# A megakernel's two interleaved scans: the GRU's VectorE operations reordered around the arguments of the other scan

## The chip, the cores and the metric

One core of one Trainium2 chip runs the whole program. The metric is the device time of one execution in microseconds (us), lower is better; "ns" marks the few numbers below a microsecond. The engines are called as in the profile: PE is TensorE (PEld its weight loads), DVE is VectorE, ACT is ScalarE, POOL is GpSimd, and SP is SyncE, which issues the DMAs.

## What is computed

An adaLN-like block over x of shape 4 x 256 x 256. Its four parts run one behind another in the data:

```python
x = x + attn(cond_scan(cond, cond, x))          # FitzHugh-Nagumo scan, 256 steps, then causal attention
x = x + ffn(gru_scan(cond, x))                  # GRU over the new x, 256 steps, then routed experts
```

The first scan takes four Runge-Kutta stages a step. Each evaluates a derivative at an argument (q, p):

```python
i_couple = tanh(q) @ coupling.T
dq = q - q**3 / 3 - p + drive + i_couple + bias
dp = EPSILON * (q + ALPHA - BETA * p)
```

and the arguments of stages 1 to 3 and the next state are the state plus a multiple of these. The GRU step is

```python
r = sigmoid(i_r + h_r);  z = sigmoid(i_z + h_z);  n = tanh(i_n + r * h_n)     # h_* = h @ W_hh, i_* = x @ W_ih
h = (1 - z) * n + z * h
```

Attention has 16 heads and is causal, so its queries come in four blocks of 32 time steps for each of 4 batches, 8 blocks in all, each as soon as the first scan has made it; the GRU in turn starts as soon as attention has made its inputs.

## The kernel before, in words

The function `pipeline` does both scans and the attention in one software pipeline; `moe` (the experts) follows it and is not touched. Time is cut in steps u (one step of the first scan each, u = 0 to 255) and each step in four stages k = 4u + s, s = 0 to 3. The GRU runs LAG = 73 steps behind, at v = u - 73, so it starts at u = 73 and goes on alone from u = 256 to 328. Attention heads begin at u = 33, a new one every 8 stages, and each head's pieces are spread over fixed stages (`attention(k)` on each engine). From the fifth block of queries on, a head has two chunks of keys instead of one (u = 161 on).

Each engine runs its own hand-ordered list, and semaphores are all that binds them. The loop that everything hangs on goes, once in a stage:

- DVE writes the **argument** q of stage s ("argument", L593 issues it, the row reads `U<-bank,U` or, for the next step's state, `U<-bank,pair`). Below, A0 is the argument of stage 0 (the new state), and A1, A2, A3 those of the stages 1 to 3.
- ACT takes its tanh in f16 (L509), and behind it again in f32 (L520, only for a correction).
- PE multiplies by the coupling matrix (L265, four matmuls `bank<-T,C_hi`), ahead of whatever other work it has in that stage.
- DVE adds the product to what it prepared meanwhile: a square (L586), the linear part (L578 `pair<-...`), the cubic (L590) and their sum, here called the **base** of the next argument (`U<-pair`; in stage 3 `pair<-pair`). Only then can the next argument be written.

A DVE operation that reads what the one before wrote waits for a semaphore (`after(...)`). An instruction carries one wait; a second one stands ahead of it as an instruction of its own.

What the GRU adds to a step before the change, by engine:

- PE in stage 0 (L278): 16 products of the gates r and z with the f16 part of the state, `h_hi` (they wait for h_hi), then 8 with its bf16 remainder `h_lo` (they wait for h_lo). In stage 1: 3 small ones that put the bias in a bank (L420, `bhn`), 8 products of the new state's gate with h_hi and 4 with h_lo. Then the attention's pieces, and in stage 1 the 8 "rest" products of the first scan's correction (L265, `bank<-T,C_lo` and `bank<-rest,C_hi`).
- DVE: `h_hi` (L664) first in stage 0, behind it the linear part, the clamped state `ring<-U` (L671), the square `t1z` (L673), the rest of the linear part (`pair<-ring,pair`), the cubic (L679), the state `hT` (L682), the base, and `h_lo` (L688). `gpre` of r and z (L708, it waits for the products) ends stage 1 behind the base; `late` (L578, it waits for the rest products) and `gru<-gate,bank`, here called rn (L731), stand behind the base of stage 2. In stage 3 come s3 (`pair<-pair,late`), the new gate's gpre, square, y, cubic, w, a1 (L759), the base, a2 (L765), and `slow` (L769, the clamped p of the next step), and only behind these A0.
- ACT: tanh of r and z in stage 2 (L518) between its two tanhs, tanh of the new gate in stage 3 (L525) behind them.
- POOL: the sums of the first scan; S2 (L560) is waited for by s3.

## Time and profile before

| | us |
|---|---|
| median of 3 runs (1555.31 to 1560.11) | 1557.27 |
| the profiled execution, its own time | 1553.37 |
| its span | 1551.6 |
| PE busy in the span | 1300.2 (84%) |
| DVE busy | 1158.4 (75%) |
| ACT busy | 696.4 (45%) |
| POOL busy | 562.5 (36%) |

The profiled execution took 1.8 us more than its span, and 3.9 us less than the median of the runs. The first scan lies between about 12 and 1072 us of the span, the heads start at 143 us and the GRU at 311 us; the GRU's last 73 steps end at about 1292 us, and the experts follow. Busy times are unions of spans: an engine whose instructions overlap in its pipeline, as PE's and DVE's do here, can be near 100% and still have issue slots free.

### The profile page before, as it was taken

The page shows a single profiled execution, that of the slowest core. Times are in us where ns is not written, and L with a number is a line of the kernel's source. Part 1 is how long each engine was busy: PE and PEld are TensorE (multiplying, and loading weights), DVE is VectorE, ACT ScalarE, POOL GpSimd, SP SyncE. Part 2 cuts the span into 40 slices and gives each one's busy share as a digit, 9 for nine tenths or more (in the row PEclk, how much of TensorE's full clock was granted, in tenths as well). Part 3 has the DMA queues.
Part 4 walks back from the last instruction along what each step waited for, and adds up shares of the span by engine and source line. Part 5 has one row for each costly group of instructions (what it writes and reads, how often), then busy time and mean ns, then how long its engine had stood idle before and what let it go on. Part 6 is the DMA issues. An engine that isn't in the chain of part 4 may idle for free. (4 is left out here: it accounts for less than half of the span.)

```text
span 1551.6 us, 67139 instructions
## 1 busy us (share of the span) xinstructions
PE 1300.2 (84%) x22706; PEld 1053.9 (68%) x22706; DVE 1158.4 (75%) x9218; ACT 696.4 (45%) x3852; POOL 562.5 (36%) x2385
## 2 busy tenths in 40 slices
PE   2234877799999999999999999999999877798960
PEld 1223655688888788888888888888888775355640
DVE  7998888899989989998998999898333443523323
ACT  2233455555555555555555655565444213112320
POOL 4444444444444444444444444443000000430016
PEclk9999799999999999999999999999999655899985
DMA  5000222222222222222222222222232002116864
GB/s 205 1 2 12 64 79 68 74 80 80 73 71 79 76 69 74 74 76 67 77 80 65 80 69 76 70 74 80 79 91 65 3 2 90 60 55 202 259 184 119
DMA packets 86382, 124.33 MB, mean 80 GB/s; under 512 B 16608, under 2 KB 59424, under 8 KB 85408
## 3 DMA queue, kind: packets, MB, share of 16 engines
q1 hardware_dynamic: 82976, 111.74, 24.0%
q0 software_dynamic: 3072, 8.39, 1.7%
q8 instruction: 179, 2.93, 0.8%
q14 instruction: 155, 1.27, 0.3%
HBM read 98.05 MB, written 13.63 MB: 72 GB/s over the span
## 5 line engine op out<-in xcount | busy, mean ns | idle before, releaser
L509 ACT ACTIVATE T<-U 128x8 f16<-128x8 f32 x1024 | 214.2, 209 | 482.4 <-DVE U L578 481.8
L265 PE MATMUL bank<-T,C_hi 128*128 128x4 f16 (+1 forms) x4096 | 267.8, 173 | 148.0 <-ACT T L509 141.1
L265 PEld LDWEIGHTS bank<-T,C_hi 128*128 128x128 f16 x4096 | 188.7, 99 | 237.8 <-ACT T L509 191.7
L278 PE MATMUL bank<-h_hi,Whh_lo 128*128 128x64 f16 (+1 forms) x3072 | 252.3, 189 | 23.9 <-DVE h_hi L664 23.9
L278 PE MATMUL bank<-h_hi,Whh_hi 128*128 128x64 f16 (+1 forms) x3072 | 252.7, 189 | 0.0
L278 PEld LDWEIGHTS bank<-h_hi,Whh_lo 128*128 128x128 bf16 x3072 | 204.1, 98 | 29.2 <-DVE h_hi L664 29.1
L278 PEld LDWEIGHTS bank<-h_hi,Whh_hi 128*128 128x128 f16 x3072 | 205.5, 98 | 0.4
L520 ACT ACTIVATE T<-U 128x8 f32<-128x8 f32 x1024 | 197.1, 192 | 0.0
L278 PE MATMUL bank<-h_lo,Whh_hi 128*128 128x64 bf16 (+1 forms) x3072 | 174.9, 189 | 1.8 <-DVE h_lo L688 1.7
L578 DVE SCALAR_TENSOR_TENSOR U<-pair 128x16 f32<-128x16 f32 x768 | 134.4, 175 | 20.5
L586 DVE SCALAR_TENSOR_TENSOR t<-U 128x8 f32<-128x8 f32 x768 | 135.3, 176 | 18.3 <-DVE U L578 0.6
L578 DVE SCALAR_TENSOR_TENSOR U<-bank,U 128x8 f32<-128x8 f32 x768 | 124.5, 162 | 16.4 <-PE bank L265 8.4
L590 DVE SCALAR_TENSOR_TENSOR pair<-t,U 128x16 f32<-128x16 f32 x768 | 133.6, 174 | 0.1
L278 PEld LDWEIGHTS bank<-h_lo,Whh_hi 128*128 128x128 f16 x3072 | 126.0, 98 | 5.6 <-DVE h_lo L688 3.3
L535 POOL TENSOR_TENSOR left<-T 128x32 f32<-128x32 f32 x257 | 66.8, 260 | 172.7 <-ACT T L520 163.9
L558 POOL TENSOR_TENSOR S<-pair,U 128x16 f32<-128x16 f32 x256 | 57.5, 225 | 181.5 <-DVE U L578 181.5
L731 DVE SCALAR_TENSOR_TENSOR gru<-gate,bank 128x8 f32<-128x8 f32 x256 | 40.3, 158 | 96.8 <-PE bank L278 86.1
L543 POOL TENSOR_TENSOR ring<-ring 128x8 f32<-128x8 f32 x256 | 52.3, 204 | 137.1 <-DVE ring L671 137.1
L326 PE MATMUL bank<-qT,wbuf 128*128 128x128 f32 x512 | 91.7, 303 | 0.0
L334 PE MATMUL bank<-wbuf,qT 128*128 128x128 f32 x512 | 89.1, 298 | 0.0
L295 PE MATMUL bank<-qT,wbuf 128*128 128x128 f32 x512 | 89.1, 298 | 0.0
L375 PE MATMUL bank<-atT,wo 128*128 128x128 f32 x512 | 88.9, 296 | 0.0
(199 smaller groups left out, 3461.3 us busy)
## 6 DMA issues: line engine op xcount, KB each, us to landing
wbuf<-in_wqkv SPq DMA_DIRECT2D x128, 384.0 KB, 3.4
wo<-in_wo SPq DMA_DIRECT2D x128, 128.0 KB, 2.2
wgu<-in_wgu SPq DMA_DIRECT2D x32, 352.0 KB, 4.1
V<-vrow SPq DMA_DIRECT2D x512, 16.0 KB, 2.4
wdn<-in_wdn SPq DMA_DIRECT2D x32, 176.0 KB
x_exchange<-V SPq DMA_DIRECT2D x4, 1024.0 KB, 14.3
xe<-x_exchange SPq DMA_DIRECT2D x32, 128.0 KB, 2.6
y_exchange<-y SPq DMA_DIRECT2D x32, 128.0 KB, 3.8
```

Source lines behind the costliest of these rows:

```text
L265: last = mm(copies[:, :, B * mo:B * mo + B], w[:, k, P * mo:P * mo + P], x[:, B * k:B * k + B].unsqueeze(1).broadcast_to((P, r, B)), start ...
L278: last = mm(copies[:, :, at + B * mo:at + B * mo + B], w[:, k, D * g + P * mo:D * g + P * mo + P], x[:, B * k:B * k + B].unsqueeze(1).broa ...
L295: last = mm(psA[:, 0:ROWS], m.wbuf[G % 2][:, 0, h, :], m.qT[j % 2][:, h, :, :], start=(h == 0), stop=(h == DH - 1))
L326: last = mm(k_bank, m.wbuf[G % 2][:, 1, h, :], m.qT[j % 2][:, h, :, :], start=(h == 0), stop=(h == DH - 1), skip_group_check=True)
L334: last = mm(psA[:, 2 * ROWS:2 * ROWS + HD], m.qT[j % 2][:, h, :, :], m.wbuf[G % 2][:, 2, h, :], start=(h == 0), stop=(h == DH - 1))
L375: last = mm(psE[:, ROWS * mo:ROWS * mo + ROWS], m.wo[G % 2][:, P * mo:P * mo + P], m.atT[:], start=(G % NH == 0 and mo == 0), stop=(G % NH ...
L509: f(m.T16[u % 2][:, SLOT[s], :], m.U[:, s, 0, :], ACT.Tanh).then_inc(t16_ready, 1)
L520: full = f(m.T32[u % 2][:, SLOT[s], :], m.U[:, s, 0, :], ACT.Tanh)
L535: tt(m.left[:], m.T32[(u + 1) % 2][:], m.T16[(u + 1) % 2][:], ALU.subtract).then_inc(left_ready, 1)
L578: return stt(out=out, in0=in0, scalar=scalar, in1=in1, op0=ALU.mult, op1=ALU.add)
L586: return step(stt(out=m.t1[:, 0, :], in0=V, scalar=-1.0 / 3.0, in1=V, op0=ALU.mult, op1=ALU.mult))
L590: return step(stt(out=m.t2[:], in0=m.t1[:], scalar=1.0, in1=both(V), op0=ALU.add, op1=ALU.mult))
```

## The change

On DVE, while both scans run:

- `slow` and a2 move from ahead of A0 to behind it. So does h_hi: it now comes in stage 0 behind the clamped state, the linear part and the square.
- h_lo moves from ahead of A1 to behind it (`state_rest`).
- gpre of r and z moves from the end of stage 1, ahead of A2, into stage 2, between the linear part and the cubic.
- `late` moves from behind the base of stage 2 to ahead of it, and rn from ahead of A3 into stage 3, behind s3.
- the new gate's gpre moves from ahead of the square of stage 3 to between y and the cubic.

On PE, while the first scan runs (u < T), the 3 bias products and the 8 products of the new gate with h_hi move from stage 1 into stage 0, and the 8 products of r and z with h_lo from stage 0 into stage 1. For u >= T the order on PE stays. No instruction computes something else, and their number stays the same.

```diff
+            def new_hi(v, wide):
+                for piece in range(3):
+                    mm(nb[:, 0:S8], m.ident16[:], m.bhn16[:, piece, :], start=(piece == 0), stop=False, skip_group_check=True)
+                gates(sides(nb[:, 0:wide * S8], wide), ((0, 2),), [m.Whh_lo, m.Whh_hi], m.h_hi, False, False)
+
...
                     gates(side, ((0, 0), (S8, 1)), [m.Whh_lo, m.Whh_hi], m.h_hi, not opened(v), False)
-                    pe.wait_ge(h_lo_ready, v + 1)
-                    gates(side, ((0, 0), (S8, 1)), [m.Whh_hi], m.h_lo, False, True).then_inc(rz_done, 1)
+                    if u < T:
+                        new_hi(v, wide)
+                    else:
+                        pe.wait_ge(h_lo_ready, v + 1)
+                        gates(side, ((0, 0), (S8, 1)), [m.Whh_hi], m.h_lo, False, True).then_inc(rz_done, 1)
                 if v is not None and s == 1:
-                    side = sides(nb[:, 0:wide * S8], wide)
-                    for piece in range(3):
-                        mm(nb[:, 0:S8], m.ident16[:], m.bhn16[:, piece, :], start=(piece == 0), stop=False, skip_group_check=True)
-                    gates(side, ((0, 2),), [m.Whh_lo, m.Whh_hi], m.h_hi, False, False)
-                    gates(side, ((0, 2),), [m.Whh_hi], m.h_lo, False, True).then_inc(n_done, 1)
+                    if u < T:
+                        pe.wait_ge(h_lo_ready, v + 1)
+                        gates(sides(rz[:, 0:wide * 2 * S8], wide), ((0, 0), (S8, 1)), [m.Whh_hi], m.h_lo, False, True).then_inc(rz_done, 1)
+                    else:
+                        new_hi(v, wide)
+                    gates(sides(nb[:, 0:wide * S8], wide), ((0, 2),), [m.Whh_hi], m.h_lo, False, True).then_inc(n_done, 1)
...
+                base = 0
+                if u and u <= T:
+                    dve.wait_ge(v_ready, 4 * u + 1)
+                    ts(now[:, STATE, :], U[:, 0, 0, :], CLAMP, -CLAMP, ALU.min, ALU.max).then_inc(state_ready, 1)
+                if fhn:
+                    if u:
+                        after(slow)
+                    w0 = step(fma(m.W[:], both(now[:, SLOW, :]), -DT / 2 * PSCALE, now[:, DRIVE:5:4, :]))
+                    t1 = step(stt(out=m.t1z[:, 0, :], in0=U[:, 0, 0, :], scalar=-1.0 / 3.0, in1=U[:, 0, 0, :], op0=ALU.mult, op1=ALU.mult))
                 if done:
                     after(a2)
                     stt(out=m.h_hi[:], in0=m.a1[:], scalar=0.5, in1=m.a2[:], op0=ALU.mult, op1=ALU.subtract).then_inc(h_hi_ready, 1)
                 if fhn:
-                    if u:
-                        after(slow)
-                    w0 = step(fma(m.W[:], both(now[:, SLOW, :]), -DT / 2 * PSCALE, now[:, DRIVE:5:4, :]))
-                if u and u <= T:
-                    dve.wait_ge(v_ready, 4 * u + 1)
-                    ts(now[:, STATE, :], U[:, 0, 0, :], CLAMP, -CLAMP, ALU.min, ALU.max).then_inc(state_ready, 1)
-                if fhn:
-                    t1 = step(stt(out=m.t1z[:, 0, :], in0=U[:, 0, 0, :], scalar=-1.0 / 3.0, in1=U[:, 0, 0, :], op0=ALU.mult, op1=ALU.mult))
                     after(w0)
                     dve.wait_ge(state_ready, u + 1)
...
+            def state_rest(u):
+                if 0 <= u - 1 - LAG < T:
+                    dve.wait_ge(h_hi_ready, u - LAG + 1)
                     dve.wait_ge(h_full, u - LAG)
                     tt(pair(m.h_lo), hidden(m, u - LAG), pair(m.h_hi), ALU.subtract).then_inc(h_lo_ready, 1)
-                return base
-
...
+                    w = step(fma(m.W[:], both(Us[:, 1, :]), -DT * PSCALE, m.ring[par][:, i, SUM1:5, :]))
                 if gru and not opened(v):
                     dve.wait_ge(rz_done, v + 1)
                     if v % TW == 0:
                         dve.wait_ge(gi_sb, 6 * (v // TW) + 4)
                     tt(m.gpre[:, 0:2, :].rearrange("p g n -> p (g n)"), rz[:, 0:2 * S8], m.gi[v // TW % 2][:, v % TW, 0:2 * S8], ALU.add
                        ).then_inc(gate_pre, 1)
-                return base
-
-            def stage2(u, v):
-                fhn, gru = u < T, v is not None
-                par, i = ring(u)
-                base = late = rn = 0
                 if fhn:
-                    Us = U[:, 2, 0:3:2, :]
-                    dve.wait_ge(v_ready, 4 * u + 3)
-                    t1 = square(Us[:, 0, :])
-                    dve.wait_ge(sums, 5 * u + 2)
-                    w = step(fma(m.W[:], both(Us[:, 1, :]), -DT * PSCALE, m.ring[par][:, i, SUM1:5, :]))
                     t2 = cubic(Us[:, 0, :], t1)
-                    after(t2, w)
-                    base = step(fma(U[:, 3, 1:3, :], m.t2[:], DT, m.W[:]))
                 if fhn or u == T:
                     dve.wait_ge(rest_done, u + 1)
                     late = step(fma(m.late[par][:, i, 0, :], rest, DT / 6, m.drive_6[par][:, i, :]))
-                if gru:
-                    dve.wait_ge(n_done, v + 1)
-                    dve.wait_ge(gate_act, 2 * v + 1)
-                    rn = step(stt(out=m.rn[:], in0=m.gate[:, 0, :], scalar=1.0, in1=nb[:, 0:S8], op0=ALU.add, op1=ALU.mult))
-                return base, late, rn
-
-            def stage3(u, v, late, rn):
+                if fhn:
+                    after(t2, w)
+                    base = step(fma(U[:, 3, 1:3, :], m.t2[:], DT, m.W[:]))
+                return base, late
...
                     s3 = step(fma(m.S3[:], m.S2[:], THIRD, m.late[par][:, i, :, :]))
                 if gru:
+                    dve.wait_ge(n_done, v + 1)
+                    dve.wait_ge(gate_act, 2 * v + 1)
+                    rn = step(stt(out=m.rn[:], in0=m.gate[:, 0, :], scalar=1.0, in1=nb[:, 0:S8], op0=ALU.add, op1=ALU.mult))
+                if fhn:
+                    dve.wait_ge(v_ready, 4 * u + 4)
+                    t1 = square(Us[:, 0, :])
+                    after(s3)
+                    y = step(fma(m.Y[:], both(Us[:, 1, :]), -DT / 6 * PSCALE, m.S3[:]))
+                if gru:
                     after(rn)
                     if v % TW == 0:
                         dve.wait_ge(gi_sb, 6 * (v // TW) + 6)
                     fma(m.gpre[:, 2, :], m.rn[:], 0.5, m.gi[v // TW % 2][:, v % TW, 2 * S8:3 * S8]).then_inc(gate_pre, 1)
                 if fhn:
-                    dve.wait_ge(v_ready, 4 * u + 4)
-                    t1 = square(Us[:, 0, :])
-                    after(s3)
-                    y = step(fma(m.Y[:], both(Us[:, 1, :]), -DT / 6 * PSCALE, m.S3[:]))
                     t2 = cubic(Us[:, 0, :], t1)
                     after(y)
...
                 if fhn:
                     after(t2, w)
                     base = step(fma(m.NX[:], m.t2[:], DT / 6, m.W[:]))
-                if gru:
-                    dve.wait_ge(gate_act, 2 * v + 2)
-                    a2 = step(stt(out=m.a2[:], in0=m.gate[:, 1, :], scalar=1.0, in1=m.gate[:, 2, :], op0=ALU.subtract, op1=ALU.mult))
-                if fhn and u + 1 < T:
-                    after(base)
-                    par, i = ring(u + 1)
-                    slow = step(ts(m.ring[par][:, i, SLOW, :], m.NX[:, 1, :], (CLAMP - PSHIFT) / PSCALE, (-CLAMP - PSHIFT) / PSCALE,
-                                   ALU.min, ALU.max))
-                return base, a2, slow
+                return base
+
+            def new_state_part(v):
+                dve.wait_ge(gate_act, 2 * v + 2)
+                return step(stt(out=m.a2[:], in0=m.gate[:, 1, :], scalar=1.0, in1=m.gate[:, 2, :], op0=ALU.subtract, op1=ALU.mult))
...
-                base = stage1(u, v)
+                state_rest(u)
+                base = stage1(u)
...
                 if u < T:
                     after(base)
                     argument(U[:, 0, 0, :], DT / 6, m.NX[:, 0, :], 4 * u + 3)
+                    if u + 1 < T:
+                        par, i = ring(u + 1)
+                        slow = step(ts(m.ring[par][:, i, SLOW, :], m.NX[:, 1, :], (CLAMP - PSHIFT) / PSCALE, (-CLAMP - PSHIFT) / PSCALE,
+                                       ALU.min, ALU.max))
+                if v is not None:
+                    a2 = new_state_part(v)
```

Two places of the order, in a step with u odd while both scans and the attention run. On DVE, from a1 of one step to the base of the next step's stage 0; before:

```order
L759 SCALAR_TENSOR_TENSOR gru<-gate,hT 128x8
L578 SCALAR_TENSOR_TENSOR pair<-pair 128x16
L765 SCALAR_TENSOR_TENSOR gru<-gate 128x8
L769 TENSOR_SCALAR ring<-pair 128x8
L578 SCALAR_TENSOR_TENSOR U<-bank,pair 128x8
L664 SCALAR_TENSOR_TENSOR h_hi<-gru 128x8
L578 SCALAR_TENSOR_TENSOR pair<-ring 128x16
L671 TENSOR_SCALAR ring<-U 128x8
L673 SCALAR_TENSOR_TENSOR t1z<-U 128x8
L578 SCALAR_TENSOR_TENSOR pair<-ring,pair 128x8
```

and now (the lines of helpers and of moved code have other numbers: L587 is the old L578, L814 the old L769, L781 the old L765, L673 the old L671, L678 the old L673, L681 the old L664, L773 the old L759):

```order
L773 SCALAR_TENSOR_TENSOR gru<-gate,hT 128x8
L587 SCALAR_TENSOR_TENSOR pair<-pair 128x16
L587 SCALAR_TENSOR_TENSOR U<-bank,pair 128x8
L814 TENSOR_SCALAR ring<-pair 128x8
L781 SCALAR_TENSOR_TENSOR gru<-gate 128x8
L673 TENSOR_SCALAR ring<-U 128x8
L587 SCALAR_TENSOR_TENSOR pair<-ring 128x16
L678 SCALAR_TENSOR_TENSOR t1z<-U 128x8
L681 SCALAR_TENSOR_TENSOR h_hi<-gru 128x8
L587 SCALAR_TENSOR_TENSOR pair<-ring,pair 128x8
```

A0 (`U<-bank,pair`) now stands right behind the base; a2 and `slow` follow it, and h_hi has three operations more ahead of it.

On DVE, stage 2 from the linear part to s3 of stage 3; before:

```order
L578 SCALAR_TENSOR_TENSOR pair<-U,ring 128x16
L590 SCALAR_TENSOR_TENSOR pair<-t,U 128x16
L578 SCALAR_TENSOR_TENSOR U<-pair 128x16
L578 SCALAR_TENSOR_TENSOR late<-bank,drive_1 128x8
L731 SCALAR_TENSOR_TENSOR gru<-gate,bank 128x8
L578 SCALAR_TENSOR_TENSOR U<-bank,U 128x8
L578 SCALAR_TENSOR_TENSOR pair<-pair,late 128x16
```

and now:

```order
L587 SCALAR_TENSOR_TENSOR pair<-U,ring 128x16
L731 TENSOR_TENSOR gpre<-bank,gi 128x16
L599 SCALAR_TENSOR_TENSOR pair<-t,U 128x16
L587 SCALAR_TENSOR_TENSOR late<-bank,drive_1 128x8
L587 SCALAR_TENSOR_TENSOR U<-pair 128x16
L587 SCALAR_TENSOR_TENSOR U<-bank,U 128x8
L587 SCALAR_TENSOR_TENSOR pair<-pair,late 128x16
L755 SCALAR_TENSOR_TENSOR gru<-gate,bank 128x8
```

The base `U<-pair` now has gpre (ahead of the cubic) and `late` ahead of it; L731 is gpre here, and was rn before.

On PE, from the products of stage 0 over those of stage 1; before, of the pairs of gate products only the last is shown:

```order
L278 MATMUL bank<-h_hi,Whh_lo 128x16x4
L278 MATMUL bank<-h_hi,Whh_hi 128x16x4
L278 MATMUL bank<-h_lo,Whh_hi 128x16x4 x8
L265 MATMUL bank<-T_1,C_hi 128x4 x4
L420 MATMUL bank<-bhn,ident 128x8 x3
```

and now, from the last of the eight new-gate products on:

```order
L278 MATMUL bank<-h_hi,Whh_hi 128x16x4
L265 MATMUL bank<-T_1,C_hi 128x4 x4
L278 MATMUL bank<-h_lo,Whh_hi 128x16x4 x12
L367 MATMUL bank<-ident,av 128x128
```

Between the coupling products of stages 0 and 1 there are 27 matmuls (16 + 3 + 8) instead of 24, and behind those of stage 1 12 (8 + 4) instead of 15.

## Rows read from the trace of the kernel before

**Rows 1.** Stretches, `L671` alone: stretch us, DVE busy and count, PE clock, DMA share, GB/s

```profile
12.00:143.00 131.00, 5.25 (x32) 1.00 0.09 38
143.00:311.50 168.50, 6.84 (x41) 0.94 0.23 68
311.50:669.50 358.00, 13.94 (x88) 1.00 0.26 76
669.50:1072.00 402.50, 15.27 (x96) 1.00 0.25 73
```

**Rows 2.** Stretches, all engines: stretch us, busy of PE, PEld, DVE, ACT, POOL

```profile
669.50:1072.00 402.50, 397.63 (x8501) 340.95 (x8500) 373.01 (x3347) 238.70 (x1395) 185.20 (x855) 1.00 0.25 73
```

**Rows 3.** Timeline, DVE, step 84, stage 0: start, duration, operation, idle before

```profile
354.16 0.15 DVE L578 SCALAR_TENSOR_TENSOR U<-bank,pair 128x8 f32<-128x8 f32 x1
...
354.66 0.20 DVE L578 SCALAR_TENSOR_TENSOR pair<-ring,pair 128x8 f32<-128x8 f32 x1
...
354.98 0.17 DVE L578 SCALAR_TENSOR_TENSOR U<-pair 128x16 f32<-128x16 f32 x1
...
355.19 0.17 DVE L578 SCALAR_TENSOR_TENSOR U<-bank,U 128x8 f32<-128x8 f32 x1
```

**Rows 4.** Timeline, DVE, step 84, stages 1 and 2

```profile
355.84 0.17 DVE L578 SCALAR_TENSOR_TENSOR U<-pair 128x16 f32<-128x16 f32 x1
355.93 0.17 DVE L708 TENSOR_TENSOR gpre<-bank,gi 128x16 f32<-128x16 f32 x1
...
356.09 0.15 DVE L578 SCALAR_TENSOR_TENSOR U<-bank,U 128x8 f32<-128x8 f32 x1
...
356.68 0.17 DVE L578 SCALAR_TENSOR_TENSOR U<-pair 128x16 f32<-128x16 f32 x1
356.79 0.17 DVE L578 SCALAR_TENSOR_TENSOR late<-bank,drive 128x8 f32<-128x8 f32 x1
...
356.98 0.17 DVE L578 SCALAR_TENSOR_TENSOR U<-bank,U 128x8 f32<-128x8 f32 x1
```

**Rows 5.** Timeline, DVE, step 84, stage 3 up to the next A0

```profile
357.45 0.18 DVE L590 SCALAR_TENSOR_TENSOR pair<-t,U 128x16 f32<-128x16 f32 x1
...
357.77 0.16 DVE L578 SCALAR_TENSOR_TENSOR pair<-pair 128x16 f32<-128x16 f32 x1
357.85 0.15 DVE L765 SCALAR_TENSOR_TENSOR gru<-gate 128x8 f32<-128x8 f32 x1
357.96 0.18 DVE L769 TENSOR_SCALAR ring<-pair 128x8 f32<-128x8 f32 x1
358.06 0.15 DVE L578 SCALAR_TENSOR_TENSOR U<-bank,pair 128x8 f32<-128x8 f32 x1
```

**Rows 6.** Timeline, PE, step 84: first gate product, coupling of stage 1, rest products

```profile
354.73 0.19 PE L278 MATMUL bank<-h_hi,Whh_lo 128*128 128x64 f16 x1
...
355.29 0.42 PE L278 MATMUL bank<-h_lo,Whh_hi 128*128 128x64 bf16 x8
355.65 0.25 PE L265 MATMUL bank<-T,C_hi 128*128 128x4 f16 x4
...
356.47 0.28 PE L265 MATMUL bank<-rest,C_hi 128*128 128x64 bf16 x4
```

**Rows 7.** Timeline, DVE, step 197: nmax ahead of A2

```profile
827.21 0.35 DVE L639 TENSOR_REDUCE nmax<-bank 128x1 f32<-128x192 f32 x1
827.48 0.15 DVE L578 SCALAR_TENSOR_TENSOR U<-bank,U 128x8 f32<-128x8 f32 x1
```

**Rows 8.** Timeline, PE, step 197: the rest products end, coupling of stage 2

```profile
827.66 0.28 PE L265 MATMUL bank<-rest,C_hi 128*128 128x64 bf16 x4
827.93 0.25 PE L265 MATMUL bank<-T,C_hi 128*128 128x4 f16 x4
```

**Rows 9.** Timeline, DVE, step 12 (first scan alone), its last two operations

```profile
65.60 0.19 DVE L769 TENSOR_SCALAR ring<-pair 128x8 f32<-128x8 f32 x1
65.71 0.15 DVE L578 SCALAR_TENSOR_TENSOR U<-bank,pair 128x8 f32<-128x8 f32 x1
```

27 lines of the change are left out of this document (18 added, 9 removed).

## The prediction

> **What bounds the kernel now.** I looked first at the stretches, since the change touches only the time of the two scans. The clamped state L671 runs once in a step, so its count gives the steps of a stretch and their mean length [rows 1]: 131.0 us / 32 = 4.09 us for the first scan alone, 168.5 / 41 = 4.11 with attention beside it, 358.0 / 88 = 4.07 with the GRU too, and 402.5 / 96 = 4.19 in the last part, where the heads have two chunks. PE was granted its full clock in three of them and 0.94 of it in the second. That makes 257 steps; the GRU's tail from 1072 us and the experts behind it keep their order on PE, and on DVE nothing of weight moves there, so I cost them at nothing.
>
> Then the timeline of one typical step of the third stretch, step 84, A0 to A0 from 354.16 to 358.06 = 3.90 us [rows 3, 5]. (The means above are longer by a few steps in 32 that carry a block's extra work.) A stage is a race of two paths from one argument to the next: tanh and products, and the DVE's own chain to the base. The reader should see who ends last: in stage 0 the base starts at 354.98, lasts 0.17, and A1 follows 0.04 later at 355.19 [rows 3], so DVE decides. A2 at 356.09 comes 0.08 after the base's end, behind two GRU and attention operations [rows 4]. A3 at 356.98 stands 0.13 after its base's end, behind `late` and rn [rows 4]; `late` had waited for the rest products on PE, which end at 356.47 + 0.28 = 356.75 [rows 4, 6]. In stage 3 the base ends at 357.93, but A0 comes at 358.06, behind a2 and `slow` [rows 5]. So DVE's chain decides nearly every stage, and PE enters through `late`.
>
> In the last stretch PE is busy 397.6 of 402.5 us and its loads 341.0 [rows 2]. There PE itself sets most stages; what it waits for is the odd steps' stage 2: products of A2 start at 827.93, while the rest products ahead of them, four that begin about 0.03 apart from 827.66, leave it free at 827.78, so PE idles 0.15 us every second step [rows 8]. That wait comes from A2, which is held by the 0.35 us reduction L639 ahead of it: A2 starts 0.27 behind it [rows 7].
>
> **The price of an operation.** On DVE an independent operation starts 0.08 to 0.09 us behind the start of the one ahead (gpre at 355.93 behind a base at 355.84 that takes 0.17), and a dependent one 0.04 behind the end [rows 3, 4]. One moved off the path therefore gives back 0.08 to 0.11, not its duration. The Trainium skill, page "VectorE: DVE Perf Modes", section "The DRAIN you can't avoid", states that the next operation does not start until the pipe is empty, and that the number of operations is what to reduce. By that rule all 35 operations of a step would add up, about 35 x 0.165 = 5.8 us (an estimate from the durations), whatever their order, and the change would be worth 0. These rows show overlapping operations and a step of 3.90 us, so the trace disagrees and the places do matter.
>
> **The change, stage by stage, in the third stretch (step 84 as the model).**
>
> Stage 3: a2 and `slow` leave the path. A0 can follow the base by 0.16 + 0.04 = 0.20 instead of 0.29 [rows 5]: -0.09. rn takes the slot that gpre had ahead of the square: 0. gpre goes between y and the cubic (357.45 now, [rows 5]); a slot is 0.08, of which some 0.03 was waiting for the square anyway: +0.05. Sum -0.04.
>
> Stage 0: behind A0 now stand `slow`, a2, state, linear part, square and h_hi, six slots of 0.08 on average, before the second linear part; it starts about 0.54 to 0.57 behind A0 instead of 0.50 [rows 3], the upper end if its second wait, an instruction of its own, costs 0.03 more. A1 follows as before: +0.03 to +0.06. h_lo behind A1 sits in the time in which the square waits for A1 anyway: 0.
>
> Stage 1: without gpre, A2 follows the base by 0.17 + 0.04 = 0.21 instead of 0.25 in even steps [rows 4]: -0.04. In odd steps the reduction moves up by gpre's slot: -0.08.
>
> Stage 2, the dear part: gpre ahead of the cubic costs +0.06, but what ends last is another: `late` now stands ahead of the base and waits for PE's rest products. On PE, stage 1 has three matmuls less, but starts 0.03 later, because A1 is later: rest ends 0.09 - 0.03 = 0.06 earlier, at about 356.69 (0.42 - 0.19 for seven steps from matmul to matmul is 0.033 each, [rows 6]). Then `late` at 356.73, the base one slot behind at 356.81, and A3 0.21 behind that, 357.02 against 356.98 [rows 4]. Measured from A2, which is earlier by what stage 1 saved, stage 2 is +0.05 in even and +0.08 in odd steps.
>
> Sum: even -0.04 + 0.03 - 0.04 + 0.05 = 0.00, odd -0.04 + 0.03 - 0.08 + 0.08 = -0.01, each up to 0.03 higher. I take +0.01 x 88 = **+0.9 us**.
>
> PE in stage 0 hides the earlier products only just: h_hi now ends 0.46 + 0.16 = 0.62 behind A0, so the gate products start some 0.05 later, at 0.67, where now they start 0.57 behind A0 [rows 3, 6]. 27 of them take 27 x 0.031 to 0.033 = 0.84 to 0.89, up to 1.51 to 1.56. The coupling products of A1 come 355.65 - 355.19 = 0.46 behind A1 [rows 3, 6], so at 1.03 + 0.03 + 0.46 = 1.52. If this cover is gone, every 0.01 counts.
>
> Last stretch: the total of PE's matmuls in two steps stays, and their idle 0.15 goes away only if A2 of the odd step is earlier. The reduction moves up by 0.08, but this step's A1 is late by 0.03 to 0.06 of its own and by what the even step's A3 (there behind rest products that end as late as now, then `late`, base: +0.10, less 0.04 in stage 3) passes on, 0.06. So 0.01 to 0.04 per two steps is lost; I take +0.01 per step x 96 = **+1.0 us**.
>
> First scan alone: `slow` leaves the path. It stands 0.11 ahead of A0 [rows 9] and itself waits 0.03 for the base; without it A0 is 0.07 earlier. Behind A0 it delays the linear part, +0.01. -0.06 x 32 = **-2.0 us**. With attention beside it (41 steps) I count this for the even steps only, since in odd ones the products of stage 3 come out of PE too late for an earlier A0: -0.03 x 41 = **-1.3 us**.
>
> Total -2.0 - 1.3 + 0.9 + 1.0 = -1.4 us. Against the profiled execution's 1553.37 that is 1552.0; the median of the runs stands 3.9 above it, so **1555.9 us**. A change of 0.3% is 4.7 us, about what a measurement of this kernel can tell from none.
>
> **Bounds of what no row shows.** No row shows the new waits. For the second linear part the low end is its old place, 0.50, and the high end the end of h_hi plus a blocked wait, 0.62 + 0.10 = 0.72; I take 0.54 to 0.57, since the state that it waits for is ready long before. For `late` the low end is no cost (-0.065 a step against my sum), the high one +0.04 more.
>
> **The rivals.**
>
> 1. *The stages' costs don't appear, the savings do* (faster). If the rest products end early enough that `late` no longer decides, stage 2 costs 0.065 less in each of 88 steps, -5.7 us, and in the last stretch A2 of the odd steps eats half of PE's idle: -0.04 x 96 = -3.8. 1555.9 - 9.5 = **1546.4 us**. For it: three matmuls fewer ahead of rest. Against: rest products end only 0.04 ahead of `late` today [rows 4, 6]. Chance 0.30.
>
> 2. *PE's stage 0 becomes the bound* (slower). Place: the gate products wait for h_hi, which ends at 0.62 and no longer right behind A0, and with three more of them they push A1's coupling products. It decides from the point where h_hi's end plus 0.05 plus 27 matmuls passes 1.52 behind A0. If h_hi ends at 0.70 (one slot later, or the second wait in the chain as above), the products end at 1.59 to 1.64, +0.08 on A2: +7.0 us over 88 steps, and half that per step in the last stretch, +3.8, less what DVE's slack hides. **1563 to 1567 us**. For it: the cover is thinner than 0.05. Against: h_lo's wait inside stage 0 is gone, which cost PE about 0.04. Chance 0.26.
>
> 3. *PE already sets all stages from 311 us on*, so nothing of DVE's reorder shows: -3.3 alone, **1554.0 us**. For it: PE 397.6 of 402.5 us. Against: rows 3 to 5, where A1 and A0 wait for DVE's own chain. The Trainium skill, page "Perfetto Trace Analysis", section "Identifying the Most-Contended Engine", says that PE's busy share is no good measure and the weight loads' is better: 341.0 of 402.5 = 85% by rows 2, against 99%; the trace's idle 0.15 agrees that PE isn't full. Chance 0.10.
>
> **How the numbers follow.** Forecast 0.34; with rival 3 that makes 0.44 for no change. Faster 0.30, slower 0.26. An error of 0.04 us in each of 184 GRU steps is 7.4 us, so the forecast's own range is 1548.5 to 1563.3. The range reaches from rival 1 to the near part of rival 2: 1546 to 1565.
>
> **What would show it.** In the profile after: A0 0.20 behind its base and `slow` behind A0 (stage 3 right); the second linear part 0.54 to 0.57 behind A0; the base of stage 2 right behind `late`, and `late` just behind the rest products' end; a wait of PE for h_hi in stage 0; PE's idle 0.15 in odd steps kept. Steps of the first stretch should be 0.06 shorter, of the third 3.90 still. I am wrong if the GRU steps move by more than 0.03 either way, and above all if A1's products start later than 0.46 behind A1.

## The result, and the profile after

The change makes the kernel a little faster: 1551.63 us in the median of 20 runs, against 1558.46 us for the kernel before in 20 runs beside them. The ratio is 0.9935 (95%: 0.9912 to 0.9958). That is 0.65% less, outside the 0.3% that the prediction called no change, and the median is 4.3 us below the predicted time. Two of the 20 runs were disturbed; they count in the median and not in the ratio, and without them the means are 1549.2 and, before, 1559.1 us. The ratio is worth some 10 us of 1558.

The profiled execution took 1552.65 us (before 1553.37), so this pair shows nearly nothing of the gain, and one has to see why before reading anything from it. The same view of stretches as [rows 1], for the kernel after; the clamped state is L673 here:

```profile
12.00:140.00 128.00, 5.52 (x32) 1.00 0.10 40
140.00:312.50 172.50, 6.84 (x40) 0.86 0.22 66
312.50:668.00 355.50, 14.35 (x87) 0.99 0.26 77
668.00:1069.00 401.00, 15.62 (x95) 1.00 0.25 73
```

The bounds of a view fall between steps, so I set the stretches from A0 to A0 instead, of u = 1, 33, 73, 160 and 255, and worked them out from the starts of those rows. PE's granted clock stands behind each length:

| stretch (us, clock) | before | after |
|---|---|---|
| first scan alone, u 1 to 33 | 126.8 (1.00) | 123.3 (1.00) |
| with attention, u 33 to 73 | 168.3 (0.94) | 172.8 (0.86) |
| with the GRU, u 73 to 160 | 358.1 (1.00) | 355.5 (0.99) |
| two chunks a head, u 160 to 255 | 402.5 (1.00) | 400.9 (1.00) |
| the GRU's tail | 220.8 (0.82) | 221.4 (0.82) |
| the experts | 259.1 (0.84) | 260.8 (0.83) |

Where the clock was full or nearly so, the scans gained 3.5 + 2.6 + 1.6 = 7.7 us. The 2.6 is too low. In this profile the eight steps from u = 96 on stood at a clock of 0.90 and took 35.2 us, where the kernel before took 33.4 for them at 1.00. In the profile of a repetition of the same kernel (after_again, below) they took 33.0, and the whole stretch 353.3 us at 1.00, 4.8 less than before. At full clock the three stretches therefore gained 3.5 + 4.8 + 1.6 = 9.9 us, most of what the ratio says.

The second stretch lost 4.5 us, and it lost them where PE's clock was low. Its steps that stood at full clock in both profiles can be set beside each other, 13 even and 13 odd ones: in the median the same step is 0.082 shorter in even u, all of it in stage 3, and 0.004 in odd u. The view of all engines by stretches, after:

```profile
223.00:243.00 20.00, 16.63 (x150) 13.95 (x149) 13.57 (x105) 8.04 (x46) 7.20 (x35) 0.56 0.21 61
243.00:263.00 20.00, 17.45 (x184) 14.39 (x185) 14.43 (x116) 8.61 (x50) 7.81 (x37) 0.67 0.21 61
```

and the same 40 us before:

```profile
223.00:243.00 20.00, 15.53 (x194) 11.96 (x194) 17.22 (x131) 9.60 (x56) 8.59 (x41) 0.91 0.27 82
243.00:263.00 20.00, 15.15 (x211) 11.64 (x208) 18.10 (x139) 10.49 (x62) 10.01 (x48) 1.00 0.21 61
```

At a granted clock of 1.00 (2.4 GHz) DVE issues 139 operations in 20 us; at 0.56, near the lower level of 1.2 GHz, it issues 105. In these 40 us the kernel after did 221 of DVE's operations where the one before did 270. This stretch differs from run to run of one kernel, as the section on the hardware shows, so the ratio of many runs is the result, and the profile shows the steps' mechanics only in the stretches at full clock.

**The first scan alone.** The timeline of DVE at the end of step 12, after:

```profile
64.29 0.17 DVE L587 SCALAR_TENSOR_TENSOR pair<-pair 128x16 f32<-128x16 f32 x1
64.50 0.17 DVE L587 SCALAR_TENSOR_TENSOR U<-bank,pair 128x8 f32<-128x8 f32 x1
64.58 0.16 DVE L814 TENSOR_SCALAR ring<-pair 128x8 f32<-128x8 f32 x1
```

A0 starts 0.04 behind the base's end (64.29 + 0.17 = 64.46), and `slow` 0.08 behind A0, where it hides. In [rows 9] it stood ahead of A0. The median step of this stretch went from 3.768 to 3.667 us, nearly all of it in stage 3 (1.071 to 0.974).

**Step 84, with the GRU.** DVE's timeline after, from A0 to A0, 355.75 to 359.61 = 3.86 us, to be read beside [rows 3 to 5]:

```profile
355.75 0.17 DVE L587 SCALAR_TENSOR_TENSOR U<-bank,pair 128x8 f32<-128x8 f32 x1
...
356.21 0.16 DVE L681 SCALAR_TENSOR_TENSOR h_hi<-gru 128x8 f16<-128x8 f32 x1
356.29 0.17 DVE L587 SCALAR_TENSOR_TENSOR pair<-ring,pair 128x8 f32<-128x8 f32 x1
...
356.58 0.18 DVE L587 SCALAR_TENSOR_TENSOR U<-pair 128x16 f32<-128x16 f32 x1
356.79 0.17 DVE L587 SCALAR_TENSOR_TENSOR U<-bank,U 128x8 f32<-128x8 f32 x1
...
357.42 0.17 DVE L587 SCALAR_TENSOR_TENSOR U<-pair 128x16 f32<-128x16 f32 x1
357.51 0.15 DVE L654 RECIPROCAL rsum<-esum 128x1 f32<-128x1 f32 x1
357.63 0.17 DVE L587 SCALAR_TENSOR_TENSOR U<-bank,U 128x8 f32<-128x8 f32 x1
...
358.32 0.17 DVE L587 SCALAR_TENSOR_TENSOR late<-bank,drive 128x8 f32<-128x8 f32 x1
358.40 0.17 DVE L587 SCALAR_TENSOR_TENSOR U<-pair 128x16 f32<-128x16 f32 x1
358.60 0.17 DVE L587 SCALAR_TENSOR_TENSOR U<-bank,U 128x8 f32<-128x8 f32 x1
...
359.42 0.16 DVE L587 SCALAR_TENSOR_TENSOR pair<-pair 128x16 f32<-128x16 f32 x1
359.61 0.17 DVE L587 SCALAR_TENSOR_TENSOR U<-bank,pair 128x8 f32<-128x8 f32 x1
```

PE's timeline of the same step, beside [rows 6]:

```profile
356.43 0.20 PE L278 MATMUL bank<-h_hi,Whh_lo 128*128 128x64 f16 x1
356.93 0.22 PE L397 MATMUL bank<-bhn,ident 128*128 128x8 bf16 x3
357.26 0.25 PE L265 MATMUL bank<-T,C_hi 128*128 128x4 f16 x4
...
358.00 0.28 PE L265 MATMUL bank<-rest,C_hi 128*128 128x64 bf16 x4
```

The reader should see the following. All four arguments stand 0.19 to 0.21 behind the start of their base. Nothing stands between them but, ahead of A2, one operation of the attention (`rsum`), which fits in. `late` starts 0.04 behind the end of the rest products (358.00 + 0.28 = 358.28), the base one slot behind it at 358.40, and so A3 is as late as PE's rest products make it. The second linear part starts 0.54 behind A0, and the gate products 0.68, now 0.06 behind h_hi's end (356.37). The coupling products of A1 come 357.26 - 356.79 = 0.47 behind A1, as before: the 27 products in front of them end just in time.

Step by step it is less noisy. The medians of A-to-A distances over the steps 75 to 127 (those that open a block of 16 left out), even and odd steps apart, in us, here and for the experiments:

| kernel | stage 0 | stage 1 | stage 2 | stage 3 | step |
|---|---|---|---|---|---|
| before | 1.030 / 1.027 | 0.901 / 0.994 | 0.888 / 0.838 | 1.079 / 1.096 | 3.902 / 3.960 |
| after | 1.044 / 1.044 | 0.843 / 0.891 | 0.974 / 0.920 | 1.014 / 1.014 | 3.879 / 3.872 |
| slow_ahead | 1.011 / 1.012 | 0.848 / 0.897 | 0.968 / 0.918 | 1.106 / 1.107 | 3.936 / 3.935 |
| late_behind | 1.044 / 1.044 | 0.850 / 0.899 | 0.896 / 0.886 | 1.016 / 1.020 | 3.808 / 3.848 |
| pe_old | 1.093 / 1.094 | 0.825 / 0.871 | 1.064 / 1.017 | 1.015 / 1.015 | 3.999 / 3.996 |
| slow_only | 1.022 / 1.024 | 0.899 / 0.991 | 0.893 / 0.834 | 1.030 / 1.070 | 3.845 / 3.921 |
| late_ahead | 1.026 / 1.027 | 0.898 / 0.991 | 0.993 / 0.897 | 1.067 / 1.067 | 3.986 / 3.984 |
| pe_old_late_behind | 1.092 / 1.092 | 0.825 / 0.868 | 0.931 / 0.889 | 1.065 / 1.090 | 3.913 / 3.940 |
| gpre_behind | 1.057 / 1.042 | 0.842 / 0.893 | 0.859 / 0.848 | 1.250 / 1.254 | 4.012 / 4.038 |
| slow_rn | 1.025 / 1.025 | 0.900 / 0.993 | 0.855 / 0.814 | 1.065 / 1.125 | 3.847 / 3.954 |
| slow_gpre | 1.025 / 1.025 | 0.863 / 0.912 | 1.053 / 1.043 | 0.987 / 0.989 | 3.929 / 3.970 |

Before against after: stage 3 gives back 0.065 and 0.082, stage 1 0.058 and 0.103, stage 2 costs 0.086 and 0.082, stage 0 costs 0.014 and 0.017.

**The last stretch.** All engines, after, beside [rows 2]; then DVE and PE in step 197, beside [rows 7, 8]:

```profile
668.00:1069.00 401.00, 394.37 (x8502) 340.47 (x8501) 360.83 (x3345) 248.83 (x1395) 183.39 (x855) 1.00 0.25 73
```

```profile
825.93 0.35 DVE L648 TENSOR_REDUCE nmax<-bank 128x1 f32<-128x192 f32 x1
826.20 0.16 DVE L587 SCALAR_TENSOR_TENSOR U<-bank,U 128x8 f32<-128x8 f32 x1
```

```profile
826.40 0.28 PE L265 MATMUL bank<-rest,C_hi 128*128 128x64 bf16 x4
826.65 0.25 PE L265 MATMUL bank<-T,C_hi 128*128 128x4 f16 x4
```

PE does the same 8501 or 8502 matmuls in 1.5 us less. The reduction still holds A2 by 0.27 and A2's products still come 0.45 behind A2. But both have moved up together: over the steps 193 to 254 (block openings left out) the odd steps' stage 1 went from 1.100 to 1.000. The whole step went from 4.044 to 4.107 us in even and from 4.103 to 3.983 in odd steps.

### The profile page after: what moved, and what is told of

Same layout as the page of the kernel before. It is cut to its first block and busy times, and to the rows that moved or that the text cites. A ratio compares the mean times of both kernels' runs of the same rounds, so it can differ in the third digit from the quotient of the medians.

```text
span 1550.9 us, 67395 instructions
## 1 busy us (share of the span) xinstructions
PE 1299.5 (84%) x22706; PEld 1059.8 (68%) x22706; DVE 1127.4 (73%) x9218; ACT 720.8 (46%) x3852; POOL 557.8 (36%) x2385
## 5 line engine op out<-in xcount | busy, mean ns | idle before, releaser
L278 PE MATMUL bank<-h_hi,Whh_lo 128*128 128x64 f16 (+1 forms) x3072 | 244.7, 190 | 28.6 <-DVE h_hi L681 28.2
L278 PE MATMUL bank<-h_hi,Whh_hi 128*128 128x64 f16 (+1 forms) x3072 | 243.4, 189 | 0.0
L587 DVE SCALAR_TENSOR_TENSOR U<-bank,U 128x8 f32<-128x8 f32 x768 | 126.9, 165 | 37.9 <-PE bank L265 12.3
L278 PE MATMUL bank<-h_lo,Whh_hi 128*128 128x64 bf16 (+1 forms) x3072 | 145.0, 189 | 0.0
L587 DVE SCALAR_TENSOR_TENSOR U<-pair 128x16 f32<-128x16 f32 x768 | 134.8, 176 | 11.5
L595 DVE SCALAR_TENSOR_TENSOR t<-U 128x8 f32<-128x8 f32 x768 | 131.3, 171 | 12.7 <-issue 0.9
L544 POOL TENSOR_TENSOR left<-T 128x32 f32<-128x32 f32 x257 | 70.2, 273 | 192.9 <-ACT T L529 183.9
L278 PEld LDWEIGHTS bank<-h_lo,Whh_hi 128*128 128x128 f16 x3072 | 114.7, 98 | 0.0
L326 PE MATMUL bank<-qT,wbuf 128*128 128x128 f32 x512 | 93.5, 307 | 0.0
L295 PE MATMUL bank<-qT,wbuf 128*128 128x128 f32 x512 | 90.7, 302 | 0.0
```

What stands on the lines that cost most here:

```text
L278: last = mm(copies[:, :, at + B * mo:at + B * mo + B], w[:, k, D * g + P * mo:D * g + P * mo + P], x[:, B * k:B * k + B].unsqueeze(1).broa ...
L295: last = mm(psA[:, 0:ROWS], m.wbuf[G % 2][:, 0, h, :], m.qT[j % 2][:, h, :, :], start=(h == 0), stop=(h == DH - 1))
L326: last = mm(k_bank, m.wbuf[G % 2][:, 1, h, :], m.qT[j % 2][:, h, :, :], start=(h == 0), stop=(h == DH - 1), skip_group_check=True)
L544: tt(m.left[:], m.T32[(u + 1) % 2][:], m.T16[(u + 1) % 2][:], ALU.subtract).then_inc(left_ready, 1)
L587: return stt(out=out, in0=in0, scalar=scalar, in1=in1, op0=ALU.mult, op1=ALU.add)
L595: return step(stt(out=m.t1[:, 0, :], in0=V, scalar=-1.0 / 3.0, in1=V, op0=ALU.mult, op1=ALU.mult))
```

## The experiments

Eleven kernels ran, in three groups (the first four of the table, the next four, the last three), each timed in five rounds against the kernel before on the same chip.

| kernel | median us (runs) | ratio to before | 95% |
|---|---|---|---|
| after_again | 1552.72 (12) | 0.9929 | 0.9888 to 0.9970 |
| late_behind | 1548.48 (12) | 0.9913 | 0.9878 to 0.9948 |
| slow_ahead | 1559.71 (12) | 1.0014 | 0.9982 to 1.0046 |
| pe_old | 1567.44 (12) | 1.0035 | 0.9999 to 1.0071 |
| slow_only | 1539.51 (9) | 0.9898 | 0.9867 to 0.9928 |
| late_ahead | 1568.05 (12) | 1.0048 | 1.0020 to 1.0076 |
| gpre_behind | 1574.03 (6) | 1.0104 | 1.0060 to 1.0149 |
| pe_old_late_behind | 1552.74 (12) | 0.9962 | 0.9933 to 0.9991 |
| slow_only_again | 1545.55 (12) | 0.9917 | 0.9880 to 0.9955 |
| slow_rn | 1551.89 (12) | 0.9940 | 0.9905 to 0.9975 |
| slow_gpre | 1558.41 (12) | 0.9996 | 0.9965 to 1.0027 |

The theory from this profile: `slow` behind A0 carries the gain, and of the GRU's moves `late` ahead of the base is the one that costs. The rival: the gain comes from PE's new order or from gpre, and `slow` is worth no more than the 0.04 forecast.

### after_again: the change once more

> The changed kernel as it is, as the measure for the three beside it: 0.9935 of before, some 1548 us. Typical steps as in its profile: 3.667 us for the first scan alone, 3.87 with the GRU, and 4.11 and 3.95 (even and odd u) in the last stretch. Whether its spread of 1538 to 1561 us goes with the granted clock is to be seen from the clocks of these runs.

Measured 0.9929 after 0.9935, and the same steps (3.879 and 3.874). The gain stands. Its second stretch took 178.7 us at a clock of 0.81, still slower than the 172.8, and its third 353.3 us at 1.00.

### slow_ahead: the change with `slow` and a2 ahead of A0 again

```diff
                 base = stage3(u, v, late)
+                if v is not None:
+                    a2 = new_state_part(v)
+                if u + 1 < T:
+                    after(base)
...
+                    slow = step(ts(m.ring[par][:, i, SLOW, :], m.NX[:, 1, :], (CLAMP - PSHIFT) / PSCALE, (-CLAMP - PSHIFT) / PSCALE,
+                                   ALU.min, ALU.max))
                 attention(4 * u + 3)
```

> The changed kernel with a2 and slow ahead of A0 again. Theory (A0 behind the base at once is the main gain): +0.11 in stage 3, back -0.04 or so in stage 0, in which two slots fewer stand ahead of the second linear part; first stretch +0.10 less 0.02, GRU steps +0.06; ratio to before 1.003 to 1.008. Rival (what slow and a2 give in stage 3 is taken back in stage 0, so their place is neutral): ratio 0.992 to 0.996, as the changed kernel.

The ratio is 1.0014: the whole gain is gone. Its table row shows where: stage 3 +0.092, stage 0 -0.033, the rest as in the kernel after. The first scan alone took 126.1 us again, against 126.8 before.

This kernel keeps the clamped state in its new place ahead of the linear part, so that place doesn't carry the gain. It is worth 0.020 a step in the first scan (stage 0 0.989 here, 1.009 before), and the move of `slow` by itself 0.084 there (3.751 to 3.667).

### late_behind: the change with `late` behind the base

```diff
                     t2 = cubic(Us[:, 0, :], t1)
-                if fhn or u == T:
-                    dve.wait_ge(rest_done, u + 1)
-                    late = step(fma(m.late[par][:, i, 0, :], rest, DT / 6, m.drive_6[par][:, i, :]))
                 if fhn:
                     after(t2, w)
                     base = step(fma(U[:, 3, 1:3, :], m.t2[:], DT, m.W[:]))
+                if fhn or u == T:
+                    dve.wait_ge(rest_done, u + 1)
+                    late = step(fma(m.late[par][:, i, 0, :], rest, DT / 6, m.drive_6[par][:, i, :]))
```

> The changed kernel with late behind the base of stage 2 again, nothing else moved. Theory (late's wait for the rest products holds the base, 0.11 us a step in the typical GRU step): the base comes at 2.54 behind A0 instead of 2.66, A3 0.11 earlier, step 3.87 becomes 3.77 to 3.80; in the last stretch PE hides most of it; -6 to -10 us against the changed kernel, ratio to before 0.987 to 0.990. Rival (the rest products or POOL's sum decide A3 and s3 wherever late stands): step unchanged within 0.02, ratio 0.993 to 0.995.

DVE's timeline, step 84, stage 2 from the cubic to A3:

```profile
366.86 0.17 DVE L599 SCALAR_TENSOR_TENSOR pair<-t,U 128x16 f32<-128x16 f32 x1
367.06 0.21 DVE L587 SCALAR_TENSOR_TENSOR U<-pair 128x16 f32<-128x16 f32 x1
367.18 0.15 DVE L587 SCALAR_TENSOR_TENSOR late<-bank,drive 128x8 f32<-128x8 f32 x1
367.30 0.17 DVE L587 SCALAR_TENSOR_TENSOR U<-bank,U 128x8 f32<-128x8 f32 x1
```

The base follows the cubic at once, 0.20 behind its start, and A3 0.24 behind the base. Stage 2 is 0.078 (even) and 0.034 (odd) shorter than in the kernel after, the third stretch 350.4 us against 353.3 in after_again, both at full clock. The step is shorter by 0.071 and 0.024, where 0.11 was expected. The time as a whole is 0.9913, not apart from the 0.9929 beside it by these intervals: its profiled second stretch took 182.0 us at 0.85. The place of `late` is therefore shown by the steps, and its worth in the whole time is not.

### pe_old: the change with PE's old order, h_lo ahead of A1

```diff
-                    if u < T:
-                        new_hi(v, wide)
-                    else:
-                        pe.wait_ge(h_lo_ready, v + 1)
-                        gates(side, ((0, 0), (S8, 1)), [m.Whh_hi], m.h_lo, False, True).then_inc(rz_done, 1)
+                    pe.wait_ge(h_lo_ready, v + 1)
+                    gates(side, ((0, 0), (S8, 1)), [m.Whh_hi], m.h_lo, False, True).then_inc(rz_done, 1)
                 if v is not None and s == 1:
...
+                    new_hi(v, wide)
...
                 base = stage0(u, a2, slow)
+                state_rest(u)
```

> The changed kernel with PE's old order (new gate's products in stage 1, those with h_lo in stage 0) and h_lo ahead of A1 again. Theory (the move on PE pays for late's place: with three matmuls more behind A1's products the rest products end 0.09 later): A3 0.09 later, typical GRU step 3.96 instead of 3.87, ratio to before 0.998 to 1.002. Rival (the move on PE gives nothing by itself): step 3.87 to 3.89, ratio 0.993 to 0.995.

Slower by 0.0106 in ratio than the kernel after on the same chip. The steps are 0.12 longer: +0.050 in stage 0, -0.02 in stage 1, +0.09 to +0.10 in stage 2. The 0.05 in stage 0 isn't PE's. It comes from h_lo, which stands ahead of A1 again: it starts 0.15 behind the base, and A1 0.26 behind it, where the kernel after and the one before have 0.21 (in the one before h_lo starts 0.09 behind the base). DVE's timeline, step 84:

```profile
358.91 0.17 DVE L580 SCALAR_TENSOR_TENSOR U<-pair 128x16 f32<-128x16 f32 x1
359.06 0.17 DVE L694 TENSOR_TENSOR h_lo<-hT,h_hi 128x8 bf16<-128x8 f32 x1
359.17 0.17 DVE L580 SCALAR_TENSOR_TENSOR U<-bank,U 128x8 f32<-128x8 f32 x1
...
360.45 0.17 DVE L592 SCALAR_TENSOR_TENSOR pair<-t,U 128x16 f32<-128x16 f32 x1
360.78 0.17 DVE L580 SCALAR_TENSOR_TENSOR late<-bank,drive 128x8 f32<-128x8 f32 x1 [0.16 <-PE bank L265]
```

DVE stands idle for 0.16 between the cubic and `late`, for the rest products, and the base waits behind it. In the kernel after that gap is 0.07 (358.08 + 0.17 = 358.25 to 358.32). So PE's move shortens the wait of `late`; how much of the 0.12 is due to that, pe_old_late_behind shows.

### late_ahead: the kernel before with `late` alone ahead of the base

```diff
                     t2 = cubic(Us[:, 0, :], t1)
-                    after(t2, w)
-                    base = step(fma(U[:, 3, 1:3, :], m.t2[:], DT, m.W[:]))
                 if fhn or u == T:
...
+                if fhn:
+                    after(t2, w)
+                    base = step(fma(U[:, 3, 1:3, :], m.t2[:], DT, m.W[:]))
```

> The kernel before with one thing done: late ahead of the base of stage 2. Theory (late's wait for the rest products then holds the base): typical GRU step of the third stretch +0.10 to +0.12, so 4.00 to 4.03; first stretch unchanged at 3.77; ratio to before 1.005 to 1.010. Rival (its place is free, since A3 stood behind late and rn anyway): step within 0.03 of 3.90 and 3.96, ratio 0.998 to 1.002.

```profile
365.83 0.17 DVE L590 SCALAR_TENSOR_TENSOR pair<-t,U 128x16 f32<-128x16 f32 x1
366.17 0.17 DVE L578 SCALAR_TENSOR_TENSOR late<-bank,drive 128x8 f32<-128x8 f32 x1 [0.16 <-PE bank L265]
```

That is DVE's timeline of step 84: the same 0.16. Stage 2 is 0.105 (even) and 0.059 (odd) longer than before, and stage 3 a little shorter, perhaps since s3 no longer follows `late` closely. The whole step is longer by 0.084 and 0.024, less than the 0.10 to 0.12 expected. The ratio, 1.0048, is clear of one.

### pe_old_late_behind: PE's old order, with `late` behind the base

The edits of pe_old and of late_behind together.

> pe_old with late behind the base of stage 2. Theory (the move on PE is worth something only while late stands ahead of the base): typical GRU step 3.81 to 3.85 against 4.00 of pe_old, 0.15 or more gained by late's place alone, and within 0.03 of late_behind; ratio to before 0.991 to 0.994. Rival (the rest products, 0.09 later, hold A3 through late wherever it stands, or PE's order matters through A1's and A2's products): step 3.90 to 4.00, ratio 0.998 to 1.003.

0.9962, and steps of 3.913 / 3.940. The theory missed, and the rival's steps came: against late_behind, PE's move and h_lo's are still worth 0.105 and 0.092 us a step (stage 0 -0.048, stage 3 -0.05 to -0.07). The 0.048 of stage 0 is h_lo's again (A1 0.26 behind its base here, 0.21 in late_behind), so PE's move by itself is worth about half. The cost of `late` is cut by the two together only from 0.086 / 0.056 with PE's old order (pe_old against this one) to 0.071 / 0.024 with the new one.

### slow_only: the kernel before with `slow` alone behind A0

The clamped state goes ahead of the linear part, which waits for `slow`. Nothing of the GRU moves; a2 and h_hi stay.

```diff
+                if u and u <= T:
+                    dve.wait_ge(v_ready, 4 * u + 1)
+                    ts(now[:, STATE, :], U[:, 0, 0, :], CLAMP, -CLAMP, ALU.min, ALU.max).then_inc(state_ready, 1)
                 if fhn:
...
                     argument(U[:, 0, 0, :], DT / 6, m.NX[:, 0, :], 4 * u + 3)
+                    if u + 1 < T:
+                        par, i = ring(u + 1)
+                        slow = step(ts(m.ring[par][:, i, SLOW, :], m.NX[:, 1, :], (CLAMP - PSHIFT) / PSCALE, (-CLAMP - PSHIFT) / PSCALE,
+                                       ALU.min, ALU.max))
```

> The kernel before with one thing done: slow behind A0, and in stage 0 the clamped state ahead of the linear part (h_hi stays first, a2 ahead of A0, PE as before). Theory (what the change gains comes from A0 no longer waiting for slow; the GRU's moves only pay for one another): first stretch 3.67 us a step as in the changed kernel; GRU steps 0.09 shorter in stage 3 and 0 to 0.02 longer in stage 0, so 3.81 to 3.83 in even steps and 3.83 to 3.88 in odd ones, last stretch -0.03 a step as PE allows; ratio to before 0.988 to 0.993, no worse than the changed kernel. Rival (the GRU's moves carry the gain): GRU steps 3.88 or longer, ratio 0.996 to 1.0.

DVE's timeline, step 84, around A0:

```profile
350.88 0.16 DVE L578 SCALAR_TENSOR_TENSOR pair<-pair 128x16 f32<-128x16 f32 x1
350.97 0.15 DVE L765 SCALAR_TENSOR_TENSOR gru<-gate 128x8 f32<-128x8 f32 x1
351.08 0.17 DVE L578 SCALAR_TENSOR_TENSOR U<-bank,pair 128x8 f32<-128x8 f32 x1
351.16 0.16 DVE L798 TENSOR_SCALAR ring<-pair 128x8 f32<-128x8 f32 x1
```

a2 fits into the 0.20 between the base's start and A0, so it costs nothing there. In odd steps it does: A0 stands 0.26 behind its base in the median, where the kernel after has 0.20. The steps gained 0.057 and 0.039, less than expected. The ratio is 0.9898, and 0.9917 when repeated in the third group:

> slow_only once more, beside the two kernels built on it: typical GRU steps 3.80 (even) and 3.885 (odd) again, ratio to before 0.988 to 0.992, whatever the clock of the second stretch does.

The steps of the repetition are 3.846 / 3.926 in the median, as in slow_only and not the 3.80 / 3.885 expected. One small edit carries all of the gain; the whole change measured 0.9935 and 0.9929. That it is better than the whole change isn't settled, since the intervals overlap and the two were never timed side by side.

### gpre_behind: late_behind with gpre of r and z behind the base too

```diff
+                if fhn:
+                    t2 = cubic(Us[:, 0, :], t1)
+                if fhn:
+                    after(t2, w)
+                    base = step(fma(U[:, 3, 1:3, :], m.t2[:], DT, m.W[:]))
                 if gru and not opened(v):
...
                        ).then_inc(gate_pre, 1)
-                if fhn:
-                    t2 = cubic(Us[:, 0, :], t1)
-                if fhn:
-                    after(t2, w)
-                    base = step(fma(U[:, 3, 1:3, :], m.t2[:], DT, m.W[:]))
```

> The changed kernel with late behind the base (as in late_behind), and with gpre of r and z behind the base too, ahead of late. Theory (gpre ahead of the cubic costs a slot of 0.08 of which the cubic would wait 0.03 anyway): base 0.05 earlier than in late_behind, typical GRU step 3.75 to 3.78 instead of 3.81; ratio to before 0.988 to 0.991. Rival (the tanh of r and z that waits for gpre then comes too late and holds ACT ahead of the next argument's tanh, or A3 is held by late and the products): step 3.80 to 3.85, ratio as late_behind, 0.991.

The theory missed, with the sign, and the rival was far too small: 1.0104, steps 4.012 / 4.038. ACT's timeline of step 84 shows the way round:

```profile
362.01 0.22 ACT L527 ACTIVATE gate<-gpre 128x16 f32<-128x16 f32 x1 [0.56 <-DVE gpre L736]
```

and DVE's, where rn (`gru<-gate,bank`) stands ahead of the square of stage 3:

```profile
361.75 0.17 DVE L736 TENSOR_TENSOR gpre<-bank,gi 128x16 f32<-128x16 f32 x1
...
362.33 0.16 DVE L755 SCALAR_TENSOR_TENSOR gru<-gate,bank 128x8 f32<-128x8 f32 x1
```

ACT waits 0.56 for gpre (362.01 = 361.75 + 0.17 + 0.09), rn waits for that tanh to 362.33, and everything of stage 3 behind rn is late: 1.250 against 1.016. The 0.04 that stage 2 won is lost six times over.

### slow_rn and slow_gpre: slow_only with one GRU move each

slow_rn puts rn behind s3 in stage 3 and the new gate's gpre between y and the cubic; slow_gpre puts gpre of r and z from stage 1 into stage 2, ahead of the cubic. Of slow_gpre the core is:

```diff
                     w = step(fma(m.W[:], both(Us[:, 1, :]), -DT * PSCALE, m.ring[par][:, i, SUM1:5, :]))
+                if gru and not opened(v):
+                    dve.wait_ge(rz_done, v + 1)
...
+                    tt(m.gpre[:, 0:2, :].rearrange("p g n -> p (g n)"), rz[:, 0:2 * S8], m.gi[v // TW % 2][:, v % TW, 0:2 * S8], ALU.add
+                       ).then_inc(gate_pre, 1)
+                if fhn:
                     t2 = cubic(Us[:, 0, :], t1)
```

and of slow_rn:

```diff
-                if gru:
-                    dve.wait_ge(n_done, v + 1)
-                    dve.wait_ge(gate_act, 2 * v + 1)
-                    rn = step(stt(out=m.rn[:], in0=m.gate[:, 0, :], scalar=1.0, in1=nb[:, 0:S8], op0=ALU.add, op1=ALU.mult))
...
                     s3 = step(fma(m.S3[:], m.S2[:], THIRD, m.late[par][:, i, :, :]))
                 if gru:
+                    dve.wait_ge(n_done, v + 1)
+                    dve.wait_ge(gate_act, 2 * v + 1)
+                    rn = step(stt(out=m.rn[:], in0=m.gate[:, 0, :], scalar=1.0, in1=nb[:, 0:S8], op0=ALU.add, op1=ALU.mult))
```

> slow_only with rn taken from ahead of A3 into stage 3 behind s3, and the new gate's gpre from behind s3 to between y and the cubic, as the changed kernel has them. Theory (each move is worth its slot: A3 one slot of 0.08 earlier in even steps, cubic 0.05 later): typical steps 3.77 to 3.80, ratio to before 0.987 to 0.992, not to be told from slow_only. Rival (rn's place is what the GRU's moves are good for): 3.74 or less. Other rival (s3 is held by POOL's sum, so an earlier A3 gives nothing): 3.83 to 3.86.

> slow_only with gpre of r and z taken from ahead of A2 to ahead of the cubic of stage 2. Theory: A2 0.03 earlier in even and 0.08 in odd steps (the reduction moves up), base of stage 2 0.06 later; A3 in even steps stands behind late and rn and stays, so even steps 3.80 to 3.83 and odd ones 3.86 to 3.88, ratio to before 0.988 to 0.992. Rival (the tanh of r and z, later by 0.3, holds rn and with it A3, which stands behind rn here): even and odd steps +0.1 or more, ratio 0.998 to 1.005.

slow_rn missed its steps of 3.77 to 3.80: they are 3.847 / 3.954. A3 comes 0.04 (even) and 0.02 (odd) earlier, and stage 3 is longer by 0.035 and 0.055. slow_gpre loses all of slow_only's gain (0.9996), as its rival said of the ratio and the way: stage 1 gives back 0.036 / 0.079, but stage 2 costs 0.16 / 0.21. DVE's timeline of step 84 shows A3 behind a late rn:

```profile
348.95 0.15 DVE L578 SCALAR_TENSOR_TENSOR late<-bank,drive 128x8 f32<-128x8 f32 x1
349.11 0.16 DVE L732 SCALAR_TENSOR_TENSOR gru<-gate,bank 128x8 f32<-128x8 f32 x1
349.22 0.17 DVE L578 SCALAR_TENSOR_TENSOR U<-bank,U 128x8 f32<-128x8 f32 x1
```

rn stands 0.16 behind `late`, since the tanh of r and z, which waits for gpre, runs from 348.80 to 349.01 only. Taken alone neither move helps. Together with `late` and PE's moves they do no harm; the likely reason, not tested by itself, is that gpre's delay of rn doesn't matter once rn no longer stands ahead of A3.

## Why the prediction was right or wrong

The likeliest case, no change, missed: the kernel is faster by 0.65%. The time, 1551.63, is inside the range, and that it is nearer to the forecast than to rival 1's 1546.4 is luck. The forecast started from 1557.27, and the kernel before measured 1558.46 this time; as ratios the forecast is 0.9991, rival 1 0.9930, and the measured one 0.9935. By its own sign, a move of the GRU steps by more than 0.03, the prediction was wrong in the odd steps (-0.088). Two of its products are rounded up (0.06 x 32 is 1.9 and 0.03 x 41 is 1.2), which changes nothing. By the steps of the prediction:

- **What bounds it.** Right: DVE's chain ends nearly every stage, and PE enters through `late`. slow_ahead and slow_only, where no other engine's work moved, took and gave the whole gain.
- **The price of an operation.** Right: 0.08 to 0.11. Taking `slow` off the path brought A0 0.103 closer to its base in the first scan (0.313 to 0.210). That 35 operations would add up whatever their order is refuted by slow_only: the number of operations is equal, and the time is 0.8 to 1.0% less. I had taken that rule from the Trainium skill, page "VectorE: DVE Perf Modes", section "The DRAIN you can't avoid". The same section goes on that a next operation that is not held starts earlier, and with that the trace agrees: independent operations start 0.08 apart here and last 0.16.
- **First scan alone, -0.06 a step.** Mis-sized: -0.10, so -3.5 us in place of -2.0. I had subtracted the 0.03 that `slow` waited for the base. But A0 needs the same base and now waits for it in `slow`'s place, 0.04 behind its end, so the whole distance from `slow` to A0, 0.11 in [rows 9], was to be had. Behind A0 `slow` costs 0.016 (stage 0 0.989 in slow_ahead, 1.005 after), about as said, but the clamped state's new place gives back 0.020, which wasn't in my sum.
- **Stage 3, -0.04.** Mis-sized: -0.065 and -0.082. A0 did come 0.20 behind its base (0.29 before, in the median, 0.19 in step 84), so what else changed in the stage, gpre's new place between y and the cubic above all, cost 0.03 in even and 0.01 in odd steps, not 0.05.
- **Stage 0, +0.03 to +0.06.** Mis-sized: +0.014 and +0.017. The second linear part does start 0.54 behind A0, as said. But the base follows it by 0.29 (356.58 - 356.29) where it was 0.32 (354.98 - 354.66) [rows 3]; I had carried the delay on to A1 in full. Before, the second linear part came 0.10 behind the state that it waited for; now its wait for the state is over.
- **Stage 1, -0.04 and -0.08.** Right in sign, a little low: -0.058 and -0.103.
- **Stage 2, +0.05 and +0.08.** Right mechanism, the even steps mis-sized: the rest products 0.06 earlier (358.00 - 355.75 = 2.25 behind A0, against 356.47 - 354.16 = 2.31), `late` behind them, the base one slot behind. It measured +0.086 and +0.082. late_behind gives the part of `late`, 0.078 and 0.034.
- **Third stretch, 0.00 and -0.01.** The sum of the medians is -0.023 and -0.088, which is -4.9 us over 88 steps; the stretch measured -2.6 us with the eight steps at a low clock in it and -4.8 at full clock in after_again, where +0.9 was forecast.
- **Last stretch, +1.0.** Wrong sign: -1.6 us. The step of the argument that failed is that the reduction's earlier start would be eaten by this step's late A1 and by PE. A1 was late by 0.02, stage 2 cost 0.063 and 0.047, but stage 1 of the odd steps gave 0.10 and stage 3 gave 0.063 and 0.073 (the even stage 1 cost 0.035). PE, at 99% busy before, did not stand in the way: its products went along with A2. That PE itself sets most of these stages was therefore wrong too: late_behind did the same products in 399.2 us, 3.3 less than the kernel before.
- **Rival 2, PE's stage 0.** It did not decide: the coupling products come 0.47 behind A1, as before. But the cover is as thin as I had it: the gate products start 0.68 behind A0, 27 x 0.031 later it is 1.52, and the coupling products start at 357.26 - 355.75 = 1.51. h_hi ended at 0.62, as forecast, and not one slot later.
- **Rival 1.** The time went its way (0.9935 against 0.9930), the mechanism not, and that is luck. It said that stage 2 would cost nothing; it costs more than I had forecast. The time came from elsewhere: stage 3, stage 0 and the first scan each gave more than in my sum.
- **Rival 3** is out: the reorder on DVE alone is worth up to 1% (slow_only).
- **With attention beside it, -1.3.** Right, and for its reason, as far as the steps at full clock show: even steps gave 0.082 and odd ones 0.004, on average -0.04, or -1.7 us over 40 steps (an estimate from these 26). In the odd steps of the stretch the coupling products of stage 3 start 0.70 behind A3 in both kernels, and A0 0.107 behind their end, so they hold it and not `slow`. The stretch as a whole doesn't show it, since its clock (0.94 before, 0.86 after) is worth more than the term.

What stays open is how the second stretch's clock depends on the change, as the last section says. What isn't shown is a difference between late_behind, slow_only and the change in the whole time. In the last two stretches of the scans at full clock late_behind is fastest (350.4 and 399.2 us), while slow_only (353.3 and 400.7) and the change (353.3 and 401.0 in after_again) are alike.

## What to carry to other kernels

When an operation that itself waits stands ahead of the critical one, and both wait for the same producer, taking it away gives the whole distance between them; don't subtract the wait. Put the critical argument right behind its base, and everything that the next stage needs late behind it: here that one edit was all of the gain. A helper that waits for another engine should not stand ahead of a base (`late`, 0.16 us idle in pe_old and late_ahead), and one that feeds another engine should not be pushed back without following the chain around (gpre, tanh, rn). A change of many moves should be taken apart, since moves that cost and moves that pay hid each other in this one.

## What the runs showed of the hardware

The spread of one kernel's times goes with PE's mean granted clock. Of the kernel after, a run of 1538.61 us stands at 0.943 and one of 1561.58 us at 0.923; the correlation over its 18 runs of the ratio is -0.82, and that of the 12 of after_again -0.92. A straight line through the runs gives 9.5 to 11.6 us for each 0.01 of clock in the change and in slow_only, and 5.8 to 8.1 in the kernel before. At a clock of 0.940 these lines say 1556.2 to 1557.8 us for the kernel before in the three groups, 1546.6 and 1543.6 for the change and 1543.4 and 1545.0 for slow_only. So the gain isn't a gain of clock, and at equal clock slow_only and the change are alike. In the traces of the scans most low stretches lie where the heads have begun and the GRU has not (in the profile after 0.56 to 0.67 for 20 us at a time, in that of before 0.66 from 165 to 190 us); PE had been at 1.00 before the first of them, and between and behind them it was back at 1.00. The eight steps at 0.90 in the GRU's part are an exception. The tail and the experts stand at 0.82 to 0.84 in both kernels. Whether a faster first scan makes such stretches likelier (0.86 and 0.81 in the two profiles of the change, 0.94 before, 0.97 in slow_ahead, but 1.00 and 0.97 in slow_only) the runs don't settle.

The rows fit a second wait that has a price only while it blocks. The second linear part (`pair<-ring,pair`) waits for the first and for the clamped state, one of the two in an instruction of its own. DVE's timeline at the start of step 13, before:

```profile
65.92 0.17 DVE L671 TENSOR_SCALAR ring<-U 128x8 f32<-128x8 f32 x1
...
66.19 0.20 DVE L578 SCALAR_TENSOR_TENSOR pair<-ring,pair 128x8 f32<-128x8 f32 x1
```

and after:

```profile
64.70 0.17 DVE L673 TENSOR_SCALAR ring<-U 128x8 f32<-128x8 f32 x1
64.78 0.17 DVE L587 SCALAR_TENSOR_TENSOR pair<-ring 128x16 f32<-128x16 f32 x1
...
64.99 0.18 DVE L587 SCALAR_TENSOR_TENSOR pair<-ring,pair 128x8 f32<-128x8 f32 x1
```

Before, the state ends last, at 65.92 + 0.17 = 66.09, and the reader starts 0.10 behind it. After, the first linear part ends last, at 64.95, and the reader starts 0.04 behind it. It is so in all 29 such steps of the first scan: 0.104 behind the state in the kernel before and in late_ahead, which has the same order, and 0.034 behind the linear part in every kernel with the new order. That the wait, and not the order in some other way, makes the difference is argued and not tested. Their order was no part of what I had priced, and it pays in the first scan for the slot that `slow` takes there: stage 0 went from 1.009 to 1.005.
